# The tail of a graph-attention and feed-forward kernel: Silu on ScalarE, two chains in phase, and half chains at the end

**Trace summary.** How to read it: one execution, slowest core, us unless ns; L and a number is a source line. 1 busy time by engine, 2 the same in 40 slices (tenths; PEclk the granted TensorE clock), 3 DMA queues, 4 the chain that set the end, 5 groups by cost and what they waited for, 6 DMA issues and landing times.

```text
span 10950.8 us, 208267 instructions
## 1 busy us (share of the span) xinstructions
PE 9230.5 (84%) x63844; PEld 7946.2 (73%) x63844; DVE 8428.9 (77%) x40726; ACT 6101.6 (56%) x19220; POOL 7860.7 (72%) x8259
## 2 busy tenths in 40 slices
PE   7778888888888888888888888888888888888774
PEld 5667777777777777777777777777777777777653
DVE  5556678788787878878787887878888787887778
ACT  3445555555555555655555565555556555555542
POOL 5777777777777777777777777777777777777700
PEclk8888899999999999999999999999999999999975
DMA  3333333333333333333333333333333333333300
GB/s 95 110 109 108 112 109 108 110 109 111 107 111 110 107 111 109 109 109 111 109 108 111 109 109 109 110 108 110 111 107 111 109 109 110 109 109 106 106 12 2
DMA packets 441874, 1136.60 MB, mean 104 GB/s; under 512 B 134864, under 2 KB 162000, under 8 KB 440656
## 3 DMA queue, kind: packets, MB, share of 16 engines
q0 software_dynamic: 393216, 1074.27, 34.4%
q1 hardware_dynamic: 47568, 49.04, 1.5%
HBM read 1118.57 MB, written 4.19 MB: 103 GB/s over the span
## 4 chain that ended last, share of the span: by engine, by line
POOL 70%; issue 24%; PE 3%; DVE 2%; ACT 1%; POOLq 0%; DVEq 0%; ACTq 0%; DMA 0%
POOL G L438 70%; PE bank L691 1%; PE bank L446 1%; PE bank L485 0%; DVE G L1270 0%; PE bank L490 0%; DVE hh L1270 0%; DVE G L1253 0%; DVE h L1253 0%; DVE stats L1257 0%; POOLq L436 0%; DVE pr L1015 0%; DVE nm L1017 0%; DVE h L1246 0%; PE bank L571 0%
## 5 line engine op out<-in xcount | busy, mean ns | idle before, releaser
L438 POOL DMA_INDIRECT G<-in_table,row x8192 | 7852.8, 959 | 2555.4 <-issue 2494.8
L571 PE MATMUL bank<-dg,G 128*128 128x128 f32 x16384 | 3484.4, 297 | 541.6 <-issue 435.4
L573 PE MATMUL bank<-G,dg 128*128 128x128 f32 x16384 | 3425.0, 294 | 0.0
L571 PEld LDWEIGHTS bank<-dg,G 128*128 128x128 f32 x16384 | 2763.7, 212 | 684.1 <-issue 553.0
L573 PEld LDWEIGHTS bank<-G,dg 128*128 128x128 f32 x16384 | 2751.5, 211 | 0.0
L799 ACT ACTIVATE dg<-ident,wt 128x128 f32<-128x128 f32 x8192 | 2497.1, 399 | 0.0
L794 ACT ACTIVATE prT<-bank 128x512 f32<-128x512 f32 x1494 | 754.9, 538 | 1509.6 <-PE bank L446 1509.4
L485 PE MATMUL bank<-kT,qz 128*128 128x512 f32 x2048 | 1072.1, 606 | 58.2 <-ACT qz L785 38.8
L490 PE MATMUL bank<-vv,prT 128*128 128x16 f32 x8192 | 1004.7, 263 | 44.3 <-ACT prT L794 44.3
L490 PEld LDWEIGHTS bank<-vv,prT 128*128 128x128 f32 x8192 | 968.4, 193 | 90.9 <-ACT prT L794 69.2
L653 PE MATMUL bank<-VV,prT 128*128 128x128 f32 x2560 | 472.4, 321 | 519.1 <-ACT prT L794 519.1
(11 more groups left out here) (216 smaller groups left out, 15368.8 us busy)
## 6 DMA issues: line engine op xcount, KB each, us to landing
G<-in_table,row POOLq DMA_INDIRECT x8192
adjA<-in_adj SPq DMA_DIRECT2D x64, 256.0 KB, 3.0
adjB<-in_adj SPq DMA_DIRECT2D x64, 256.0 KB, 2.8
xin<-in_x SPq DMA_DIRECT2D x16, 256.0 KB, 4.0
x<-in_x SPq DMA_DIRECT2D x16, 256.0 KB
out_y<-xo SPq DMA_DIRECT2D x15, 256.0 KB, 2.6
G<-in_pkq SPq DMA_DIRECT2D x1, 512.0 KB, 7.1
G<-in_pkk SPq DMA_DIRECT2D x1, 512.0 KB, 8.3
```

The lines of the kernel that those rows point to most:

```text
L438: gp.indirect_dma_start(out=G[i][:, j, :], out_offset=None, in_=a["table"][:, :], in_offset=bass.IndirectOffsetOnAxis(ap=row[i][:, j:j + 1 ...
L571: pe.matmul(psK, G[i][:, j, 0:D], dg[:, j, :], start=j == 0, stop=j == TOPK - 1, skip_group_check=True)
L573: last = pe.matmul(psV, dg[:, j, :], G[i][:, j, D:2 * D], start=False, stop=j == TOPK - 1, skip_group_check=True)
```

**Timings so far.**

| | before |
|---|---|
| time, median of 3 runs | 10942.81 us |
| the profiled execution's own time | 10952.5 us |
| span of its profile | 10950.8 us |
| TensorE matmul busy | 9230.5 us (84%) |
| VectorE busy | 8428.9 us (77%) |
| ScalarE busy | 6101.6 us (56%) |
| GpSimd busy | 7860.7 us (72%) |
| 10700 to 10800 us: TensorE, VectorE, ScalarE busy | 56.42, 89.79, 32.55 us |
| 10800 to 10951 us: TensorE, VectorE, ScalarE busy | 66.96, 110.45, 37.95 us |
| granted TensorE clock in both stretches | 0.50 |

**Computes.**

```python
def step(h, _):                      # 30 times, each on the result of the last
    h = h + 0.01 * jnp.tanh(h)
    h = h * jax.nn.sigmoid(h)        # = silu(h)
    h = _layernorm(h, ln_w, ln_b)
    h = jnp.einsum('bsc,dc->bsd', h, W) + b
    return (h, None)
x, _ = jax.lax.scan(step, x, None, length=N_ITERS)   # N_ITERS = 30
# and outside of it: x = x + _L1_ffn_ref(_layernorm(x), ln_w, ln_b, W, b)
```

**Patch.** In the joint stretch and in the half chains, ScalarE computes Silu in place, and VectorE's gate is left out there (with Silu in place of (tanh + 1) times h, the values are half as large, and the constant added to the variance goes from four times EPS to EPS). In the 36 pieces the step stays as it was. The two chains now run phase by phase: both tanh, both adds, both Silu, both norms and so on. The last 12 steps of chain 1 are done as chains 2 and 3, of two tiles each; chain 3 has its matmul results in another bank. The inverse square roots are computed by the same nine instructions on VectorE.

```diff
--- before.py
+++ after.py
@@ -39,6 +39,10 @@
 
 END = SLOTS * (NB - 1) + LB
 LASTB, LASTF = NB - 1, NB - 2
+
+PIECES = SLOTS + 4
+OVERLAP = PIECES // 3
+SPLIT = ITERS - OVERLAP
 FIRST, LAST = 3, NB - 1
 TAIL = (END + SLOTS - 1) // SLOTS
 
@@ -248,11 +252,12 @@
         ba_ready, bo_ready = sem("burst_av_ready"), sem("burst_heads_ready")
         end_turn_ready, end_turn_used = sem("end_turn_ready"), sem("end_turn_used")
 
+
         CHAINS = ((th_ready, h1_ready, sg_ready, h2_ready, h2t_ready, h2tsb_ready, y_ready, f_ready),
-                  tuple(sem(n + "2") for n in ("tanh_ready", "h1_ready", "tanh_half_ready", "h2_ready", "h2T_ready",
-                                               "h2Tcopy_ready", "y_ready", "h_ready")))
-        BASE = (ITERS * LASTF, 0)
-        INPUT = ((ITERS + 1) * LASTF + 1, 1)
+                  *(tuple(sem(n + c) for n in ("tanh_ready", "h1_ready", "tanh_half_ready", "h2_ready", "h2T_ready",
+                                               "h2Tcopy_ready", "y_ready", "h_ready")) for c in "234"))
+        BASE = (ITERS * LASTF, 0, -SPLIT, -SPLIT)
+        INPUT = ((ITERS + 1) * LASTF + 1, 1, -SPLIT, -SPLIT)
 
         block = ctx.enter_context(nc.Block())
 
@@ -317,11 +322,17 @@
         PREP = (bank[3], bank[4], bank[5], bank[7])
 
 
-        HH, H1, SG = (hh[:], h2h), (h1[:], h21), (sg[:], h2s)
-        HT, PSF = (hT[:], h2T), (psH, psH2)
+        WIDE, HALF = slice(0, TILES), TILES // 2
+        TS = (WIDE, WIDE, slice(0, HALF), slice(HALF, TILES))
+        HH, H1, SG = ([w, *(v[:, t, :] for t in TS[1:])] for w, v in ((hh[:], h2h), (h1[:], h21), (sg[:], h2s)))
+        HT = (hT[:], h2T, h2T[:, 0:HALF * P], h2T[:, HALF * P:S])
+        PSF = (psH, psH2, psH2[:, 0:HALF * P], bank[3][:, 0:HALF * P])
+        WIDTH, LO = (TILES, TILES, HALF, HALF), (0, 2 * TILES, 2 * TILES, 2 * TILES + HALF)
         RDONE = [H * t + AHEAD for t in range(TILES)]
-        PIECES = SLOTS + 4
-        OVERLAP = PIECES // 3
+
+        def given(c, i):
+
+            return (CHAINS[1][7], INPUT[1] + i) if c >= 2 and i == SPLIT else (CHAINS[c][7], INPUT[c] + i)
 
         def rows(t):
             return t.rearrange("p t c -> p (t c)")
@@ -683,11 +694,11 @@
 
             def step_T(c, i):
                 pe.wait_ge(CHAINS[c][3], BASE[c] + i + 1)
-                transposes(PSF[c], rows(H1[c]), CHAINS[c][4])
+                transposes(PSF[c], rows(H1[c]), CHAINS[c][4], WIDTH[c])
 
             def step_y(c, i):
                 pe.wait_ge(CHAINS[c][5], BASE[c] + i + 1)
-                for t in range(TILES):
+                for t in range(WIDTH[c]):
                     last = pe.matmul(PSF[c][:, part(t)], HT[c][:, part(t)], wf[:], start=True, stop=True)
                 last.then_inc(CHAINS[c][6], 1)
 
@@ -720,12 +731,16 @@
                     step_T(0, i // 3)
                 if i % 3 == 2:
                     step_y(0, i // 3)
-            for i in range(ITERS):
-                if OVERLAP + i < ITERS:
-                    step_T(0, OVERLAP + i)
-                    step_y(0, OVERLAP + i)
+            for i in range(SPLIT):
+                step_T(0, OVERLAP + i)
                 step_T(1, i)
+                step_y(0, OVERLAP + i)
                 step_y(1, i)
+            for i in range(SPLIT, ITERS):
+                step_T(2, i)
+                step_T(3, i)
+                step_y(2, i)
+                step_y(3, i)
 
         @block.scalar
         def _(act):
@@ -874,8 +889,12 @@
             periods(act, slot)
 
             def step_tanh(c, i):
-                act.wait_ge(CHAINS[c][7], INPUT[c] + i)
+                act.wait_ge(*given(c, i))
                 act.activation(SG[c], HH[c] if i else hn[:], ACT.Tanh).then_inc(CHAINS[c][0], 1)
+
+            def step_silu(c, i):
+                act.wait_ge(CHAINS[c][1], BASE[c] + i + 1)
+                act.activation(H1[c], H1[c], ACT.Silu).then_inc(CHAINS[c][3], 1)
 
             def step_gate(c, i):
                 act.wait_ge(CHAINS[c][1], BASE[c] + i + 1)
@@ -910,18 +929,18 @@
                     act.activation(xf[:], xr[:], ACT.Copy).then_inc(xf_ready, 1)
                 if i % 3 == 1:
                     step_copy(0, i // 3)
-            step_tanh(0, OVERLAP)
-            for i in range(ITERS):
+            for i in range(SPLIT):
                 k = OVERLAP + i
-                if k < ITERS:
-                    step_gate(0, k)
+                step_tanh(0, k)
                 step_tanh(1, i)
-                if k < ITERS:
-                    step_copy(0, k)
-                step_gate(1, i)
-                if k + 1 < ITERS:
-                    step_tanh(0, k + 1)
+                step_silu(0, k)
+                step_silu(1, i)
+                step_copy(0, k)
                 step_copy(1, i)
+            for i in range(SPLIT, ITERS):
+                for phase in (step_tanh, step_silu, step_copy):
+                    phase(2, i)
+                    phase(3, i)
 
         @block.vector
         def _(dve):
@@ -1239,34 +1258,36 @@
 
             periods(dve, slot)
 
-            done = [0, 0]
-
             def step_add(c, i):
                 dve.wait_ge(CHAINS[c][0], BASE[c] + i + 1)
                 dve.scalar_tensor_tensor(out=H1[c], in0=SG[c], scalar=0.01, in1=HH[c] if i else hn[:], op0=ALU.mult,
                                          op1=ALU.add).then_inc(CHAINS[c][1], 1)
 
-            def step_norm(c, i):
-
-                lo = 2 * TILES * c
+            def step_gate(c, i):
                 dve.wait_ge(CHAINS[c][2], BASE[c] + i + 1)
                 dve.scalar_tensor_tensor(out=H1[c], in0=SG[c], scalar=1.0, in1=H1[c], op0=ALU.add,
                                          op1=ALU.mult).then_inc(CHAINS[c][3], 1)
+
+            done = [0] * len(CHAINS)
+
+            def step_norm(c, i, eps=EPS):
+
+                lo, w = LO[c], WIDTH[c]
                 dve.wait_ge(CHAINS[c][3], BASE[c] + i + 1)
-                for t in range(TILES):
+                for t in range(w):
                     a = put(dve.bn_stats(stats[:, lo + t, :], H1[c][:, t, :]))
                 need(a)
-                for t in range(TILES):
+                for t in range(w):
                     a = put(dve.bn_aggr(mv[:, lo + t, :], stats[:, lo + t, :]))
                 need(a)
-                for one in rsqrt_steps(mv[:, lo:lo + TILES, 1], 4 * EPS, lo, TILES):
+                for one in rsqrt_steps(mv[:, lo:lo + w, 1], eps, lo, w):
                     done[c] = put(one())
                     need(done[c])
 
             def step_out(c, i):
-                lo = 2 * TILES * c
+                lo = LO[c]
                 dve.wait_ge(CHAINS[c][6], BASE[c] + i + 1)
-                for t in range(TILES):
+                for t in range(WIDTH[c]):
                     last = dve.scalar_tensor_tensor(out=HH[c][:, t, :], in0=PSF[c][:, part(t)], scalar=ya[:, lo + t:lo + t + 1],
                                                     in1=bf[:], op0=ALU.mult, op1=ALU.add)
                 last.then_inc(CHAINS[c][7], 1)
@@ -1293,32 +1314,39 @@
                     if i == H * t - 2:
                         make_mask(1, t, 32 * LASTB + (t // 2 + 1) * 16)
                 burst(1, 1, i)
-                (step_add, step_norm, step_out)[i % 3](0, i // 3)
+                if i % 3 == 0:
+                    step_add(0, i // 3)
+                elif i % 3 == 1:
+                    step_gate(0, i // 3)
+                    step_norm(0, i // 3, 4 * EPS)
+                else:
+                    step_out(0, i // 3)
                 for t in range(TILES):
                     if i == RDONE[t] + 1:
 
                         dve.wait_ge(xf_ready, NB - 1)
                         project_B(6 + 2 * t, t, CHAINS[1][7] if t == TILES - 1 else None)
-            for i in range(ITERS):
+            for i in range(SPLIT):
                 k = OVERLAP + i
                 restart()
-                if k < ITERS:
-                    step_add(0, k)
-                if i:
-                    step_out(1, i - 1)
-                if k < ITERS:
-                    step_norm(0, k)
+                step_add(0, k)
                 step_add(1, i)
-                if k < ITERS:
-                    step_out(0, k)
-                if k == ITERS - 1:
-                    dve.wait_ge(f_ready, (ITERS + 1) * (NB - 1))
-                    dve.wait_ge(stored, 16 * (NB - 2))
-                    dve.tensor_tensor(xo[:], xf[:], hh[:], ALU.add).then_inc(o_ready, 1)
+                step_norm(0, k)
                 step_norm(1, i)
-            step_out(1, ITERS - 1)
-            dve.wait_ge(CHAINS[1][7], ITERS + 1)
-            dve.tensor_tensor(xo2, xr[:], HH[1], ALU.add).then_inc(o_ready, 1)
+                step_out(0, k)
+                step_out(1, i)
+            dve.wait_ge(f_ready, (ITERS + 1) * (NB - 1))
+            dve.wait_ge(stored, 16 * (NB - 2))
+            dve.tensor_tensor(xo[:], xf[:], hh[:], ALU.add).then_inc(o_ready, 1)
+            for i in range(SPLIT, ITERS):
```

(8 more changed lines are left out.)

**Effect.** The kernel needs nearly the same time, 0.34% less.

| | before | after |
|---|---|---|
| time, median of 6 runs each | 10943.36 us | 10907.57 us (10902.57 to 10911.94) |
| profiled execution, its span | 10952.5, 10950.8 us | 10904.91, 10903.0 us |
| chain 0's tanh of step 13 to the end of the span | 308.0 us | 268.3 us |
| joint period | 11.39 us | 9.67 us |
| a step of the last twelve | 7.87 us | 7.15 us |

The ratio is 0.9966, with an interval of 0.9955 to 0.9976: about 36 us less, between 26 and 49. "Stretch" is from here on the time from chain 0's tanh of its 13th step, with which the joint stretch begins, to the end of the span (before: 10642.79 to 10950.8 us; after: 10634.69 to 10903.0 us). It lost 39.7 us.

The account below looks back on a forecast made before the run. VectorE was taken to bound the joint stretch and the half chains. From 10942.8 us, 26 us for the joint periods and 14 us for the last 12 steps came off, 1.3 us for a table load was added: about 10904 us, range 10895 to 10915.

Parts of the forecast that it names:

- VectorE bounds the joint stretch: Both 30-step chains after the last gather: VectorE's add, gate, norm and out, twice, nearly fill the 11.39 us joint period.
- Taking the gate off saves 2 x 0.72 us a period, to 9.95 us, 26 us in all: Joint stretch: the multiply, 0.69 us plus about 0.03 us gap, leaves VectorE twice a period; 11.39 to 9.95 us, 18 periods.
- In phase, every wait is covered: Joint stretch: with both chains in phase, every wait of one is covered by the other's work, allowing 9.95 us a period.
- The lone chain takes 8.66 us a step: Last part before the change: one chain alone repeats every 8.66 us, mostly latency, waiting for ScalarE and TensorE in turn.
- Half chains go to about 7.5 us: Last 12 steps: two norms at 2.65 us, outs and adds about 2.1 us, plus restart; about 7.5 us against 8.66.
- the gap of the restart: Last 12 steps: a term added, without its own size, to norms, outs and adds to reach about 7.5 us a step.
- That the halves are what shortens the last part: Last 12 steps: becoming two half chains, again bound by VectorE, saves 14 us, at about 7.5 us against 8.66 a step.
- One table load of 1.28 us: ScalarE: a single change of its tables costs 1.28 us, entered in the sum as 1.3 us added.
- the prediction's case on the slower side: ScalarE reloads tables before both phases, 2 x 1.28 us in 30 periods: 77 us, partly hidden, about 10955 us; one in twelve.

**Why the time came out as forecast, though terms of its sum were off.**

The main cause is that the gate's multiply left VectorE. In what follows, the joint stretch is the 18 periods in which both chains take one step each; behind it stand the last 12 steps of batch 15. A norm is VectorE's statistics with the nine short steps of the inverse square root, an out its scale and bias of TensorE's product. With the gate as Silu alone, in the old order and with a whole chain at the end, the kernel took 10901.29 us against 10947.81, and its tail (from the tanh that opens the joint stretch to the end of the span) 267.7 us against 308.0. With the phase order and the half chains but the gate on VectorE it took 10942.76 us, and the tail 302.4 us. With everything, 10907.57 us against 10943.36, the tail 268.3 us. The prediction was 10904 us, in a range of 10895 to 10915.

- **VectorE bounds the joint stretch: right, but for a short wait.** With three of the nine short steps of each inverse root left out, six instructions a period, the period went from 9.67 to 8.49 us, the 1.18 us that six starts at 0.196 us make up. Of the 9.67 us, about 0.16 us are VectorE's wait for the second chain's tanh: its second add starts 0.77 us after the first and 0.03 us after that tanh ends, while the statistics start 0.61 us after the second add.
- **Taking the gate off saves 2 x 0.72 us a period, to 9.95 us, 26 us in all: direction right, size too small.** The period went to 9.67 us, and 18 of them saved 30.6 us. The step that failed was to treat the rest of the old period as full of work. With the old order and Silu alone it is 9.65 us, 1.74 us less than before. The two multiplies are 1.42 us of that; 0.27 us were waits of VectorE's out for TensorE's product: the out followed its add by 0.83 and 0.66 us before, by 0.61 us twice with Silu alone. No idle time of that sort stood in brackets, since it lay in the overlap of two instructions.
- **In phase, every wait is covered: not quite, and worth nothing with Silu.** The old order with Silu has one idle gap of 0.21 us a period. The new order closes it, and has the wait of about 0.16 us for the second tanh in its place. The periods are 9.65 and 9.67 us. Without Silu the new order is worth 11.39 - 11.06 = 0.33 us a period, about the waits for the product that Silu removes by itself (0.27 us). The two do not add up.
- **The lone chain takes 8.66 us a step: wrong, it takes 7.87 us.** The step that failed was a count. Between the two tanh that the prediction read, 86.55 us apart, lie eleven periods and not ten. That made the old last part look 9.5 us longer than it was.
- **Half chains go to about 7.5 us: a little high, measured 7.15 us.** The norm of two tiles is 2.58 us and not 2.65, outs and adds are 2.0 us and not 2.1 (the prediction speaks of eight tile outs; its 4 x 0.28 us is of the four that there are), and the gap of the restart is hidden. Here too VectorE waits for ScalarE: the second half's add starts 0.52 us after the first half's, which takes 0.42 us, and 0.03 us after its tanh ends. The step saved 0.72 us, not 1.16, in each of twelve; the last part saved 8 us where 14 were forecast. The forecast was thus 6 us too high there and, in the joint stretch, where 26 - 1.3 = 24.7 us were forecast with the table load and 30.6 were saved, 5.9 us too low. Where the joint stretch begins another 1.1 us was saved, so that the total of 38.7 us met the tail's 39.7. That two errors of about 6 us cancelled is luck: the total was right, its two parts were not.
- **That the halves are what shortens the last part: wrong.** With the whole chain kept and Silu in it, a step takes 7.22 us, and the tail 268.4 us against 268.3. The lone chain was a line of latencies, and the gate was one of its links; without the link it is about as long as the two halves one after the other on VectorE, of which each pays its full nine short steps. With the gate on VectorE halves are even slower than the whole chain, 8.01 against 7.87 us.
- **One table load of 1.28 us: right.** ScalarE's trace has one in the tail, ahead of the first Silu, and none between the Silu, Copy and Tanh that follow, so that the prediction's case on the slower side, two reloads in each of 30 periods, did not come. In the full change the load lay on the path: VectorE waited 1.25 us for the first Silu behind it. With Silu alone in the old order the load ran while ScalarE was waiting for VectorE (10681.88 to 10683.16 us, the Silu at 10684.81), and cost nothing.

The Trainium skill says on its page "ScalarE: Activation LUTs", in "Table sets: the hidden batching unit", that functions are loaded as sets and only a switch of sets costs a load; by that rule, with Silu and Tanh in one set, there is one load, and this trace agrees with its single 1.28 us. The section "What ACT_TABLE_LOAD costs" of that page adds a drain of about 1.38 us, for 2.66 us a switch. The measurement differs here: the Tanh before the load ended at 10638.30 us, the load began at 10638.32, and Silu began at 10639.61, 0.01 us after its end. The measurement decides: this switch took 1.3 us.

Of the 47.8 us between the two profiled spans, 8 lie ahead of the tail, nearly all of them between the last gather and the tail, where both kernels have the same instructions, at a granted clock of 0.79 against 0.85. They are not counted for the change: the kernel with the gate back on VectorE had 222.9 us at 0.79 there, as before had (223.1), and its instructions in that part are those of the kernel after, which had 215.8. Two more kernels with these instructions had 217.0 us at 0.84 (whole chain at the end) and 213.6 us at 0.87 (three short steps left out). Why the clock differs there stays open. The medians differ by 36 us, between 26 and 49, which fits the tail's 39.7 and cannot tell these 8 us.

**What to carry to other kernels.**

When one engine's instruction sequence fills a period, move an operation to an engine with slack first, and measure that alone, before reordering or splitting: the other measures may remove the very waits that it removes by itself, and splitting pays the cost of short instructions twice. To get a step's length from two rows far apart, count the rows between them. And when an engine looks full, compare the spacing of starts with the same pair where nothing is waited for; a wait can hide in the overlap of two instructions. It did so here in the kernel before, for TensorE's product, and in the kernel after, for ScalarE's tanh.

**What the hardware showed that was not expected.**

The phase order raised TensorE's granted clock in the joint stretch with no gain in time. Windows inside the joint stretch, of Silu alone in the old order, then of Silu in the phase order with the whole chain at the end (us, then busy time and records of TensorE, its weight loads, VectorE, ScalarE and GpSimd, granted clock, DMA share, GB/s):

```profile
10700.00:10850.00 150.00, 99.24 (x374) 77.73 (x375) 135.52 (x685) 57.70 (x94) 0.00 (x0) 0.50 0.00 1
```

```profile
10650.00:10810.00 160.00, 84.20 (x390) 75.27 (x389) 146.01 (x723) 61.42 (x100) 0.00 (x0) 0.68 0.00 1
```

The old order hands TensorE a chain at a time, with 0.69 us pauses before each product, and the clock stays at 0.50 (1.2 GHz). The phase order gives it both chains' transposes and products in one go, after 4.1 to 4.6 us of idleness, and the mean is 0.68, a mix of both levels (1.2 and 2.4 GHz). The kernel after has 0.67 in the same window, and there, in the period at 10700 us, the second chain's product took 1.71 us where the first took 2.08 us. The order does it, and not Silu: with the gate back on VectorE and the phase order it was 0.65, in the kernel before 0.50. The period with Silu was 9.65 and 9.67 us all the same, since VectorE set it.
